# A macaron transformer block on one core per sequence: weights and first FFN in halves, attention order and four masked K copies by transfers

## The chip, the cores and the metric

One Trainium2 chip, 8 cores. Each core computes one of the 8 sequences by itself; the cores exchange nothing. The metric is the device time of the slowest core, in microseconds.

## What is computed

For x of shape (8, 256, 128), float32:

```
x = x + 0.5 * ffn(layernorm(x))
x = x + attention(layernorm(x))
x = x + 0.5 * ffn(layernorm(x))

ffn(x):   h = x @ W_exp + b_exp                 # 128 -> 512
          h = butterfly(h, up_weights)          # 9 stages of 2x2 mixes, strides 1, 2, ... 256
          h = gelu(h + up_bias)
          h = butterfly(h, down_weights)
          return h @ W_con + b_con + down_bias  # 512 -> 128

attention(x):  16 heads of 8 columns; Q, K, V = x @ W + b; causal softmax(Q K^T / sqrt(8)) V,
               every head's 8 columns times WO (8, 128), summed over the heads, + 16 * bO
```

Both FFNs use the same weights. gelu is the exact one.

## The kernel before

**Weights.** The butterflies are linear, so W_exp with its nine stages becomes one matrix WUP (128 by 512), and the down side one matrix WDN. The first seven stages stay within 128 hidden lanes. The host lays the stage weights out as tables (`TAB`), whose columns are first the up side (AT_UP), then both sides' coarse levels (AT_BOTH), then the down side's fine levels (from AT_DOWN = 232 of 352 columns on). DVE multiplies levels (`E_UP`, `E_BOTH`) and spreads them to four 128 by 128 matrices each, `M_FINE[0]` and `M_COARSE[0]`; POOL does the down side (`E_DOWN`, `M_FINE[1]` L368, `M_COARSE[1]` L373). PE multiplies M_FINE with WEXP (L855, "mid"), ScalarE and DVE copy the two halves of the result to `WMID` (L442, L652), PE multiplies with M_COARSE (L865, "fold"). The eighth stage is done by ScalarE (`PART`) and DVE (`UP7`, helper L657), the ninth by matmuls of UP7 with scaled identities `DIAG` (L433, L883), which give WUP, copied by ScalarE (L454). On the down side WCON is mixed to `DN8` and `DN7` (parts `PARTD` by ScalarE and POOL L380, L384, mixes by DVE), PE makes the product of M_COARSE[1] and M_FINE[1] (L872, `PROD_DOWN`) and folds DN7 with it (L914, "fold_down"), and ScalarE copies WDN (L478).

**Rows.** A core's 256 tokens are two halves u = 0, 1 of 128. LayerNorm: DVE takes moments (L593) and aggregates (L599), POOL the power -0.5 (`RS`, L345 or L350), DVE normalises (`XN`, L603), PE transposes (L880 or L849), ScalarE copies to `XNT`. An FFN is, by halves of the tokens and chunks of 128 hidden lanes, up (L895), gelu on ScalarE (L472) to `HT`, down (L904), and the residual on DVE (L703). up(0, 1, k) uses the PSUM bank of up(0, 0, k) and so waits for its gelu.

**Attention.** K and Q are made for heads 0 to 7 in two halves of the tokens (keys(0), queries(0), keys(1), queries(1)), and for heads 8 to 15 for all tokens (keys(2), queries(2)), then V (L1056). Each is split in a high and a low part in float32r: ScalarE writes the high part (L494, L496), DVE the low one (L716, L723; semaphores `k_low`, `q_low`). A head's keys are a masked copy `KM` of K that is zero outside that head's 8 rows of each half of the partitions. 4 of them are made by DVE and ScalarE in halves of the tokens, 2 (heads 4, 5) by ScalarE, and 10 (heads 6 to 15) by POOL (L408), in the order of the heads.

13 steps, listed in `STEPS`, run through units of (half of the queries, group of four heads). A step is: scores on PE (mask L971, then L974), maxima on DVE (L746), exps on ScalarE (L522, "exps(i)"), transposes on PE (L993), a copy on DVE (L756) or ScalarE (L532), and, when a unit is whole, the product with V (L1010), a copy (`OT`), a transpose (L1036), and division by the sum on DVE (`ZH`). Steps 0 to 2 need heads 0 to 3; step 3 heads 4 to 7; step 6 heads 8 to 11; step 7 heads 12 to 15 (queries of half 0), step 10 and later the same heads for half 1. The last two heads are projected by themselves (L1022, L1031), the others through `ZH`, a transpose (L1040), `ZT` and WO (L1047).

**Order.** Everything is written out by hand: five engine programs, each in order, tied by semaphores. SP issues the input transfers in the order TAB, WEXP, x, WCON, WQK, WV, ROW, WO and then the two outputs. PE fills waits with matmuls of a constant (`warm`, L843), whose counts are WARMUP = 10, WARM_LN = (7, 1, 4), WARM_END = (2, 3, 2).

Of the kernel before, what the change touches and what calls it, by code (L numbers as in the profile page):

```python
# [5 lines left out]
F32 = mybir.dt.float32  # L6
BF16 = mybir.dt.bfloat16
F32R = mybir.dt.float32r
ALU = mybir.AluOpType
# [20 lines left out]
for n, (u, g) in enumerate(UNITS):  # L30
# [6 lines left out]
         "gpsimd": [(h, BOTH) for h in (6, 7, 8, 9, 10, 11, 12, 13, 14, 15)]}  # L37
# [16 lines left out]
FOLD_AFTER = 6  # L54
WARMUP = 10
WARM_LN = (7, 1, 4)
# [60 lines left out]
def build(nc, x, tables, w_exp, w_con, w_qk, w_v, w_o, cols, rows, out):  # L117
    ctx = ExitStack()
    with ctx:
# [53 lines left out]
        ONES = nc.const_aps.tensor(1.0, [128, 512], BF16)  # L173
        DUMMY = sb("DUMMY", [128, 1])
# [23 lines left out]
        wexp_in = sem("wexp_in")  # L198
# [38 lines left out]
        partd7_ready = sem("partd7_ready")  # L237
# [17 lines left out]
        km_act = sem("km_act")  # L255
        v_ready = sem("v_ready")
# [7 lines left out]
        ot_ready = sem("ot_ready")  # L264
        ott_done = sem("ott_done")
# [31 lines left out]
        V_BANK = P[1]  # L297
# [22 lines left out]
        def _(pool):  # L320
# [18 lines left out]

            def rstd(n):  # L340
# [17 lines left out]
            pool.wait_ge(tab_in, 16)  # L358
            for n in range(1, FINE):
# [7 lines left out]
            pool.wait_ge(m_up_ready, 2)  # L367
# [3 lines left out]
            rstd(0)  # L371
# [3 lines left out]
                               IN_B[:, :].unsqueeze(1).unsqueeze(1).to_broadcast([128, C, NA, NB]), ALU.mult).then_inc(m_down_ready, 1)  # L375

# [5 lines left out]
            for n in range(2 * C // 2):  # L382
                pool.wait_ge(dn8_ready, 2 * (n // 2) + 1)
                pool.tensor_scalar(PARTD[:, 1, n, :], DN8[:, n // 2 * 2, :],  # L384
                                   COL[:, COL_DN7 + 4 * (n // 2) + n % 2:COL_DN7 + 4 * (n // 2) + n % 2 + 1],
                                   None, ALU.mult).then_inc(partd7_ready, 1)
# [12 lines left out]
            link(pool.memset(VS[:, :, :, :], 0.0))  # L399
            pool.memset(VS[:, :, :, DH:DH + 1], 1.0).then_inc(vs_zero, 1)  # L400
            link(pool.tensor_scalar(BOH[:, :], ROW[:, ROW_BO, :], float(H), None, ALU.mult))
            for u in range(U):
                add_bias(1, u, BOH[:, :])
# [6 lines left out]
            for h, halves in MASKS["gpsimd"]:  # L410
                masked_k(h, halves)
            for u in range(U):
                rstd_half(2, u)
# [4 lines left out]
        def _(act):  # L418
# [20 lines left out]
            diagonals(DIAGONALS)  # L439

            act.wait_ge(mid_done, 1)
            act.activation(WMID[:, 0:2, :].rearrange("p c e -> p (c e)"), MID_BANK[0][:, 0:2 * (D + 1)], ACT.Copy).then_inc(mid_act, 1)  # L442
            for nb in range(2):
# [47 lines left out]
            def high_parts(n):  # L491
                a, at = KQ_OF[n]
                act.wait_ge(qkv_done, 2 * n + 1)
                act.activation(KS[:, a, at], K_AT[n], ACT.Identity, bias=COL[:, COL_BK + a:COL_BK + a + 1]).then_inc(k_high, 1)  # L494
                act.wait_ge(qkv_done, 2 * n + 2)
                act.activation(QP[:, a, 0, at], Q_AT[n], ACT.Identity, bias=BQS[:, a:a + 1]).then_inc(q_high, 1)  # L496

            def masked_k(wanted):
# [3 lines left out]
                for h, halves in MASKS["scalar"]:  # L502
                    if halves == wanted:
# [4 lines left out]
            high_parts(0)  # L508
            copy_xnt(1, 1)
            masked_k((0,))  # L510
            high_parts(1)
            masked_k((1,))
            high_parts(2)
# [21 lines left out]
            def copy_zt(u):  # L535
                act.wait_ge(zt_done, u + 1)
                act.activation(ZT[0:Z_ROWS[u], u * 128:(u + 1) * 128], ZT_BANK[u][0:Z_ROWS[u], 0:128], ACT.Copy).then_inc(zt_ready, 1)

# [13 lines left out]
            for i in range(len(STEPS) + 1):  # L552
                if i < len(STEPS):
                    exps(i)
                if i == 0:
                    masked_k(BOTH)
# [19 lines left out]
        def _(dve):  # L576
# [43 lines left out]
            def both_level(n):  # L620
# [4 lines left out]
                if n > 1:  # L625
# [15 lines left out]
            dve.tensor_tensor(M_FINE[0][:, :, :, :],  # L641
                              E_UP[FINE - 2][:, :].rearrange("p (c b) -> p c b", c=C).unsqueeze(2).to_broadcast([128, C, NA, NB]),
                              IN_A[:, :].unsqueeze(1).unsqueeze(3).to_broadcast([128, C, NA, NB]), ALU.mult).then_inc(m_up_ready, 1)
            dve.wait_ge(e_both_ready, COARSE - 1)
            dve.tensor_tensor(M_COARSE[0][:, :, :, :],
                              E_BOTH[COARSE - 2][:, 0:C * NA].rearrange("p (c a) -> p c a", c=C).unsqueeze(3).to_broadcast([128, C, NA, NB]),
                              IN_B[:, :].unsqueeze(1).unsqueeze(1).to_broadcast([128, C, NA, NB]), ALU.mult).then_inc(m_up_ready, 1)
# [3 lines left out]
            dve.wait_ge(mid_done, 2)  # L651
            dve.tensor_copy(WMID[:, 2:4, :].rearrange("p c e -> p (c e)"), MID_BANK[1][:, 0:2 * (D + 1)]).then_inc(mid_dve, 1)  # L652
# [16 lines left out]

            dve.wait_ge(up7_ready, 4)  # L670
# [4 lines left out]
            bup = BUP[:, :].rearrange("p (a c) -> p c a", a=2)  # L675
            dve.wait_ge(bup_ready, 1)
            dve.tensor_tensor(bup, UPB8[:, :, :, 0], UPB8[:, :, :, 1], ALU.add).then_inc(bup_ready, 1)


            dve.wait_ge(wcon_in, 16)  # L680
            for nb in range(2):
                for cc in range(2):
                    if nb == 0:
                        dve.wait_ge(partd8_ready, cc + 1)
                    else:
                        dve.wait_ge(partd8_pool, cc + 1)
# [492 lines left out]
```

## Time and profile before

| | us |
|---|---|
| median of the runs | 58.39 (58.11 to 58.67) |
| the profiled execution | 58.52 |
| its span on the slowest core | 56.9 |
| spans of the others | 56.0 to 56.5 |

| engine | busy us | share of the span |
|---|---|---|
| PE (matmul) | 49.0 | 86% |
| PE (weight load) | 33.8 | 59% |
| ACT (ScalarE) | 36.6 | 64% |
| DVE | 35.1 | 62% |
| POOL | 26.6 | 47% |

A timeline row has the start and the duration in us, engine, line, operation, output<-inputs with shapes, the count, and in brackets the idle time ahead of it with what ended it. A merged row covers all its instructions; one matmul of float32 data shows as two matmul rows. In the chain a row is start, duration, and engine with output and line. The span runs from the first to the last instruction; the time of an execution is longer by what lies around it.

### The profile page before, as it was taken

Reading aid. Unit: us, or ns where it says so; the run is one execution under the profiler, and the core shown is the slowest. Engines: PE = TensorE matmul, PEld = TensorE weight load, DVE = VectorE, ACT = ScalarE, POOL = GpSimd, SP = SyncE. Lnnn points to the kernel's source line nnn. Section 1 sums busy time; section 2 is a strip of 40 time slices with the busy share of each in tenths; the row PEclk is TensorE's granted clock in tenths of the full one; section 3 lists DMA queues with packets and bytes.
Section 4 is the critical chain, followed back from the end, with each engine's and each line's share of the span. In section 5 each row is a group of like instructions: output and inputs, shape, how many; then the busy total and the mean of one; then the engine's idle time right before and its main releaser. Section 6 shows DMA issues by size and latency. Waiting matters only on the chain.

```text
span 56.9 us, 1469 instructions; the slowest of 8 cores (56.0 to 56.9 us)
## 1 busy us (share of the span) xinstructions
PE 49.0 (86%) x356; PEld 33.8 (59%) x356; DVE 35.1 (62%) x105; ACT 36.6 (64%) x108; POOL 26.6 (47%) x49
## 2 busy tenths in 40 slices
PE   2998579999999987998999959999979999599930
PEld 0331548498996264873767636876755765167920
DVE  0607767987307558969998917896779548620120
ACT  0917957569888159599999992896959711028800
POOL 3725168999795786665999940000000002280000
PEclk9999999999999999999999999999999999999999
DMA  0499793000000000000000000000000000000011
GB/s 0 91 209 139 190 346 126 9 6 0 0 6 12 0 6 0 0 0 0 0 0 0 0 0 12 0 0 0 0 6 12 0 0 0 0 0 6 0 46 46
DMA packets 1592, 1.80 MB, mean 32 GB/s; under 512 B 304, under 2 KB 1072, under 8 KB 1584
## 3 DMA queue, kind: packets, MB, share of 16 engines
q1 hardware_dynamic: 1440, 1.69, 12.6%
q8 instruction: 3, 0.05, 0.4%
q14 instruction: 5, 0.04, 0.2%
q10 hardware_dynamic: 144, 0.02, 0.2%
HBM read 1.58 MB, written 0.13 MB: 30 GB/s over the span
## 4 chain that ended last, share of the span: by engine, by line
PE 55%; POOL 11%; DMA 10%; issue 8%; DVE 7%; SPq 1%; ACT 1%; DVEq 0%; POOLq 0%; ACTq 0%
POOL KM L408 11%; DMA X<-x 10%; PE P L904 7%; PE P L895 7%; PE P L993 5%; PE P L974 5%; PE P L1010 4%; PE P L843 4%; PE P L883 4%; PE P L971 3%; PE P L914 2%; PE P L935 2%; PE P L872 2%; PE P L1036 1%; PE P L1047 1%
## 5 line engine op out<-in xcount | busy, mean ns | idle before, releaser
L522 ACT ACTIVATE PX<-P,NM 128x128 f32<-128x128 f32 (+1 forms) x32 | 11.1, 422 | 2.3 <-DVE NM L746 2.1
L843 PE MATMUL P<-const-bfloat16-1.0 128*128 128x512 bf16 x29 | 9.5, 465 | 1.1 <-PEq L1139 1.1
L350 POOL TENSOR_TENSOR RS<-MV,HALF 128x1 f32<-128x1 f32 x4 | 2.2, 558 | 16.6 <-DVE MV L599 16.6
L408 POOL TENSOR_SCALAR KM<-KS,HM 128x256 fp32r<-128x256 f32 x10 | 9.1, 930 | 1.8 <-DVE KS L716 1.8
L746 DVE TENSOR_REDUCE NM<-P 128x2 f32<-128x512 f32 (+2 forms) x13 | 8.3, 646 | 2.5 <-PE P L974 2.4
L974 PE MATMUL P<-KM,QP 128*128 128x512 f32 (+1 forms) x26 | 9.1, 435 | 0.0
L993 PE MATMUL P<-IDF,PX 128*128 128x128 f32 x48 | 7.5, 275 | 0.5 <-DVE PT L756 0.4
L993 PEld LDWEIGHTS P<-IDF,PX 128*128 128x128 f32 x48 | 5.6, 140 | 2.7 <-issue 1.9
L756 DVE COPY PT<-P 128x512 f32<-128x512 f32 (+1 forms) x9 | 5.6, 627 | 0.4 <-issue 0.4
L843 PEld LDWEIGHTS P<-const-bfloat16-1.0 128*128 128x128 bf16 x29 | 3.3, 117 | 4.3 <-issue 3.3
L472 ACT ACTIVATE HT<-P,BUP 128x128 f32<-128x128 f32 x16 | 4.8, 370 | 1.4 <-PE P L895 1.4
L971 PE MATMUL P<-MSK,IDB 128*128 128x256 bf16 (+2 forms) x13 | 3.9, 302 | 1.4 <-POOL KM L408 1.0
L895 PE MATMUL P<-XNT,WUP 128*128 128x128 f32 x32 | 4.5, 277 | 0.1
L974 PEld LDWEIGHTS P<-KM,QP 128*128 128x128 f32 x26 | 4.3, 193 | 0.2
L1010 PE MATMUL P<-PT,VS 128*32 128x128 f32 x88 | 4.3, 280 | 0.0
L895 PEld LDWEIGHTS P<-XNT,WUP 128*128 128x128 f32 x32 | 4.0, 192 | 0.6 <-issue 0.6
L904 PE MATMUL P<-WDN,HT 128*128 128x128 f32 x32 | 4.2, 278 | 0.1
L904 PEld LDWEIGHTS P<-WDN,HT 128*128 128x128 f32 x32 | 3.8, 191 | 0.3 <-issue 0.3
L603 DVE TENSOR_SCALAR XN<-X,MV,RS 128x128 f32<-128x128 f32 x6 | 2.7, 464 | 1.3 <-POOL RS L350 1.3
L433 ACT ACTIVATE DIAG<-IDF,COL 128x128 f32<-128x128 f32 x8 | 2.4, 387 | 1.6 <-DMA COL<-cols 1.6
L428 ACT ACTIVATE XNT<-P 128x128 f32<-128x128 f32 x4 | 1.1, 277 | 3.7 <-PE P L849 3.7
L971 PEld LDWEIGHTS P<-MSK,IDB 128*128 128x128 bf16 x13 | 1.3, 97 | 3.3 <-issue 3.3
(110 smaller groups left out, 90.0 us busy)
## 6 DMA issues: line engine op xcount, KB each, us to landing
WEXP<-w_exp SPq DMA_DIRECT2D x1, 258.0 KB, 3.8
WCON<-w_con SPq DMA_DIRECT2D x1, 256.0 KB, 5.5
WQK<-w_qk SPq DMA_DIRECT2D x1, 256.0 KB, 5.7
ROW<-rows SPq DMA_DIRECT2D x1, 256.0 KB, 6.7
TAB<-tables SPq DMA_DIRECT2D x1, 176.0 KB, 3.3
X<-x SPq DMA_DIRECT2D x1, 128.0 KB, 5.6
WO<-w_o SPq DMA_DIRECT2D x1, 128.0 KB, 6.5
out<-Y SPq DMA_DIRECT2D x2, 64.0 KB, 1.5
```

What stands on the lines that cost most here:

```text
L408: pool.tensor_scalar(KM[:, h, :], KS[:, h // HPS, :], HM[:, h % HPS:h % HPS + 1], None, ALU.mult).then_inc(km_pool, 1)
L472: act.activation(HT[:, c, u * 128:(u + 1) * 128], FFN_UP[n][k][:, 0:128], ACT.Gelu, bias=BUP[:, c:c + 1])\
L522: ins = act.activation(PX[:, i % 2, n * keys:(n + 1) * keys], S_BANK[i % 3][:, n * keys:(n + 1) * keys], ACT.Exp, bias=NM[:, i % 3, n:n + ...
L746: dve.tensor_reduce(NM[:, i % 3, 0:n], S_BANK[i % 3][:, 0:width(i)].rearrange("p (n k) -> p n k", n=n), AX.X, ALU.max, negate=True).then_i ...
L756: dve.tensor_copy(PT[:, i % PT_BUFS, 0:width(i) // 128, :], PT_BANK[i % 2][:, 0:width(i)].rearrange("p (n q) -> p n q", q=128)).then_inc(p ...
L843: pe.matmul(bank[:, :], ONES[:, 0:128], ONES, start=True, stop=True)
L895: pe.matmul(FFN_UP[n][k][:, 0:128], WUP[:, c * 128:(c + 1) * 128], XNT[:, u * 128:(u + 1) * 128], start=True, stop=True).then_inc(up_done, 1)
L904: ins = pe.matmul(FFN_DOWN[n][u][:, 0:D], HT[:, c, u * 128:(u + 1) * 128], WDN[:, c, :], start=k == 0, stop=k == C - 1)
L971: pe.matmul(by_tile[:, 1::2, :] if u else by_tile, IDB[:, :], MSK[:, 0:len(heads), :], start=True, stop=False, skip_group_check=True)
L974: ins = pe.matmul(ps[:, 0:width(i)], QP[:, a, part, u * 128:(u + 1) * 128], KM[:, HPG * g + heads.start:HPG * g + heads.stop, 0:(u + 1) * ...
L993: ins = pe.transpose(PT_BANK[i % 2][:, n * 128:(n + 1) * 128], PX[:, i % 2, n * 128:(n + 1) * 128], IDF[:, :])
L1010: ins = pe.matmul(OT_BANK[n % 3][quadrant(r), 0:128], VS[:, keys, HPG * g + r, :], PT[:, i % PT_BUFS, (r - heads.start) * (u + 1) + keys, ...
```

## The change

It has these parts.

- SP: TAB is loaded in two pieces and WEXP in two; x is issued fifth instead of third.
- M_FINE[0] and M_COARSE[0] are made in halves, PE's mid matmuls follow by halves; DVE copies WMID ahead of the moments; ScalarE makes six DIAG ahead of its WMID copy and two behind.
- POOL: VS is cleared at the start instead of behind RS of the second LayerNorm; RS of the first comes behind both M_DOWN; two of the four PARTD of the last down stage go to ScalarE (`part7`), one of them behind the first gelu.
- PE: the fourth DIAG matmul no longer stands behind the transposes; the down product is made in two pieces around them; fold_down(0) and fold_down(1) stand later among the up matmuls; the first FFN's down matmuls go chunks (0, 1) of both halves, then (2, 3) of both. The WDN copies go from ScalarE to DVE.
- Attention: keys for heads 8 to 15 and V are made per half ahead of step 0, V in another bank, and queries(2) behind step 0. WARM_LN becomes (7, 1, 2). ScalarE makes head 4's copy ahead of exps(0), and head 5's and the high part of queries(2) behind.
- Heads 12 to 15 of KM: ScalarE writes zeros over all of them, and SP copies for each head two blocks of 8 partitions by 1 KB from KS, after `k_low` 3. PE waits for all eight at step 7. POOL keeps heads 6 to 11 and does them ahead of the bias sums.
- End: the output copy of the unit before the last goes to ScalarE, the copy of ZT for half 0 to DVE; projected_z(0) stands behind the last head's product; POOL normalises half 0 for the last FFN.

```diff
...
-         "gpsimd": [(h, BOTH) for h in (6, 7, 8, 9, 10, 11, 12, 13, 14, 15)]}
+         "gpsimd": [(h, BOTH) for h in (6, 7, 8, 9, 10, 11)]}
+BY_DMA = range(12, 16)
+DMAS = 2 * len(BY_DMA)
...
+OT_ON_VECTOR = LAST - 2
 WARMUP = 10
-WARM_LN = (7, 1, 4)
+WARM_LN = (7, 1, 2)
...
-            sp.dma_start(TAB[:, :], tables).then_inc(tab_in, 16)
-            sp.dma_start(WEXP[:, :, :].rearrange("p c d -> p (c d)"), w_exp).then_inc(wexp_in, 16)
+            sp.dma_start(TAB[:, 0:AT_DOWN], tables[:, 0:AT_DOWN]).then_inc(tab_in, 16)
+            for n in range(2):
+                sp.dma_start(WEXP[:, 2 * n:2 * n + 2, :].rearrange("p c d -> p (c d)"),
+                             w_exp[:, n * 2 * (D + 1):(n + 1) * 2 * (D + 1)]).then_inc(wexp_in[n], 16)
+            sp.dma_start(TAB[:, AT_DOWN:TABLE], tables[:, AT_DOWN:TABLE]).then_inc(down_in, 16)
             sp.dma_start(X[0][:, :, :].rearrange("p u d -> p (u d)"), x).then_inc(x_in, 16)
...
+            sp.wait_ge(km_zero, 1)
+            sp.wait_ge(k_low, 3)
+            for h in BY_DMA:
+                for top in (0, HALF_ROWS):
+                    at = slice(top + h % HPS * DH, top + (h % HPS + 1) * DH)
+                    sp.dma_start(KM[at, h, :].bitcast(F32), KS[at, h // HPS, :].bitcast(F32)).then_inc(km_dma, 16)
...
+            rstd_half(2, 0)
+            pool.wait_ge(rs_ready, U * 2 + 1)
+            pool.tensor_scalar(XN[:, 0, :], X[2][:, 0, :], MV[:, 0, 0:1], RS[:, 0:1], ALU.subtract, ALU.mult).then_inc(xn_ready, 1)
+            rstd_half(2, 1)
...
-            for k in range(C):
-                gelu(0, 0, k)
-            copy_wdn(0)
-            for k in range(C):
-                if k == 2:
-                    copy_wdn(1)
-                gelu(0, 1, k)
+            gelu(0, 0, 0)
+            part7(1)
+            for k in range(1, C):
+                gelu(0, 0, k)
+            for k in range(C):
+                gelu(0, 1, k)
+            act.activation(BQS[:, :], COL[:, COL_BQ:COL_BQ + STACKS], ACT.Copy, scale=SCALE).then_inc(biases_ready, 1)
             act.activation(DUMMY[:, :], HALF[:, 0:1], ACT.Exp)
+            for h in BY_DMA[::2]:
+                ins = act.activation(KM[:, h:h + 2, :].rearrange("p h s -> p (h s)"), ZEROS, ACT.Copy)
+            ins.then_inc(km_zero, 1)
...
-            high_parts(2)
+            high_k(2)
+            masked_k(BOTH, (4,))
...
+            dve.wait_ge(mid_done, 2)
+            dve.tensor_copy(WMID[:, 2:4, :].rearrange("p c e -> p (c e)"), MID_BANK[1][:, 0:2 * (D + 1)]).then_inc(mid_dve, 1)
             dve.wait_ge(x_in, 16)
             for u in range(U):
                 moments(0, u)
-            dve.wait_ge(mid_done, 2)
-            dve.tensor_copy(WMID[:, 2:4, :].rearrange("p c e -> p (c e)"), MID_BANK[1][:, 0:2 * (D + 1)]).then_inc(mid_dve, 1)
...
+            for nb in range(2):
+                dve.wait_ge(wdn_done, nb + 1)
+                dve.tensor_scalar(WDN[:, 2 * nb:2 * nb + 2, :].rearrange("p c e -> p (c e)"), WDN_BANK[nb][:, 0:2 * D],
+                                  0.5, None, ALU.mult).then_inc(wdn_ready, 1)
...
-            product_down()
+            for u in range(U):
+                for c in (2 * u, 2 * u + 1):
+                    ins = product_down(c)
+                pe.wait_ge(xn_ready, u + 1)
+                pe.transpose(P[4][:, u * 128:(u + 1) * 128], XN[:, u, :], IDF[:, :]).then_inc(xnt_done, 1)
+            ins.then_inc(prod_down_done, 1)
...
-            fold_down(0)
             for k in range(C):
                 if k == 2:
-                    fold_down(1)
+                    fold_down(0)
                 up(0, 1, k)
-
-            for u in range(U):
-                for k in range(C):
-                    down(0, u, k)
+            fold_down(1)
+
+            for ks in ((0, 1), (2, 3)):
+                for u in range(U):
+                    for k in ks:
+                        down(0, u, k)
...
             transposed_x(1, 1)
+            keys_second(0)
+            values(0)
             warm(WARM_LN[2])
             pe.wait_ge(xnt_ready, U + 2)
             keys(1).then_inc(qkv_done, 1)
             queries(1).then_inc(qkv_done, 1)
+            keys_second(1).then_inc(qkv_done, 1)
+            values(1).then_inc(qkv_done, 1)
...
+                if HPG * g + heads.start == BY_DMA[0]:
+                    pe.wait_ge(km_dma, 16 * DMAS)
...
             pv_head(before)
             transposed_o(LAST - 2)
+            pv_head(last)
             projected_z(0)
-            pv_head(last)
             transposed_o(LAST - 1)
...
```

## Rows read from the trace of the kernel before

**Rows 1.** The page's first line.
```profile
span 56.9 us, 1469 instructions; the slowest of 8 cores (56.0 to 56.9 us)
```

**Rows 2.** The chain that ended last: start, duration, what.
```profile
1.50 0.43 SPq L307
...
1.98 5.57 DMA X<-x
...
27.10 6.33 POOL KM L408 x7
```

**Rows 3.** Timeline of PE in the attention.
```profile
27.18 0.38 PE L971 MATMUL P<-MSK,IDB 128*128 128x512 bf16 x1 [0.27 <-POOL KM L408]
...
32.23 0.64 PE L1010 MATMUL P<-PT,VS 128*32 128x128 f32 x16
33.57 0.38 PE L971 MATMUL P<-MSK,IDB 128*128 128x512 bf16 x1 [0.70 <-POOL KM L408]
```

**Rows 4.** Timeline of DVE, first FFN to the end.
```profile
7.63 0.49 DVE L593 BATCH_NORM_STATS2 ST<-X 128x6 f32<-128x128 f32 x2 [0.84 <-DMA X<-x]
8.04 0.41 DVE L652 COPY WMID<-P 128x258 f32<-128x258 f32 x1
...
8.69 0.61 DVE L657 SCALAR_TENSOR_TENSOR UP<-P,COL,PART 128x129 f32<-128x129 f32 x2
9.62 0.61 DVE L657 SCALAR_TENSOR_TENSOR UP<-P,COL,PART 128x129 f32<-128x129 f32 x2 [0.32 <-ACT PART L424]
...
17.00 0.29 DVE L703 TENSOR_TENSOR X<-XB,P 128x128 f32<-128x128 f32 x1 [2.05 <-PE P L904]
...
18.86 0.34 DVE L603 TENSOR_SCALAR XN<-X,MV,RS 128x128 f32<-128x128 f32 x1
19.74 0.87 DVE L603 TENSOR_SCALAR XN<-X,MV,RS 128x128 f32<-128x128 f32 x1 [0.55 <-POOL RS L350]
...
23.92 0.68 DVE L746 TENSOR_REDUCE NM<-P 128x4 f32<-128x512 f32 x1
...
49.04 0.33 DVE L603 TENSOR_SCALAR XN<-X,MV,RS 128x128 f32<-128x128 f32 x1
```

**Rows 5.** Timeline of PE in the first stage.
```profile
8.60 0.68 PE L865 MATMUL P<-WMID,M_COARSE_UP 128*128 128x129 f32 x4 [0.26 <-DVE WMID L652]
...
11.29 0.67 PE L883 MATMUL P<-DIAG,UP 128*128 128x256 f32 x2
...
12.69 1.06 PE L895 MATMUL P<-XNT,WUP 128*128 128x128 f32 x8
...
15.84 1.95 PE L904 MATMUL P<-WDN,HT 128*128 128x128 f32 x16
```

**Rows 6.** Timeline of ACT up to the first exps.
```profile
9.15 0.63 ACT L424 ACTIVATE PART<-P,COL 128x129 f32<-128x129 f32 x2 [0.32 <-PE P L865]
...
13.45 1.13 ACT L472 ACTIVATE HT<-P,BUP 128x128 f32<-128x128 f32 x4
...
19.74 0.28 ACT L428 ACTIVATE XNT<-P 128x128 f32<-128x128 f32 x1 [1.42 <-PE P L849]
...
24.20 0.47 ACT L494 ACTIVATE KS<-P,COL 128x256 fp32r<-128x256 f32 x1 [0.34 <-PE P L935]
...
25.01 1.13 ACT L522 ACTIVATE PX<-P,NM 128x128 f32<-128x128 f32 x4
26.00 0.93 ACT L504 ACTIVATE KM<-KS,HM 128x256 fp32r<-128x256 f32 x2
```

**Rows 7.** Timeline of POOL.
```profile
9.44 1.06 POOL L373 TENSOR_TENSOR M_COARSE_DOWN<-E_BOTH,IN_B 128x512 f32<-128x512 f32 x1
...
19.58 0.95 POOL L399 MEMSET VS<- 128x1024 f32 x1
...
48.05 0.57 POOL L350 TENSOR_TENSOR RS<-MV,HALF 128x1 f32<-128x1 f32 x1 [14.62 <-DVE MV L599]
```

**Rows 8.** Transfers by issuing line: size, median us from issue to landing.
```profile
ROW<-rows SPq DMA_DIRECT2D x1, 256.0 KB, 6.7
...
out<-Y SPq DMA_DIRECT2D x2, 64.0 KB, 1.5
```

More of the change, by code:

```diff
@@ L255, in build @@
         km_act = sem("km_act")
+        km_zero = sem("km_zero")
+        km_dma = sem("km_dma")
         v_ready = sem("v_ready")
@@ L381, in _ @@
                                    None, ALU.mult).then_inc(partd8_pool, 1)
[L382 to L386, printed above, removed]
+            for nb in range(2):
+                pool.wait_ge(dn8_ready, 2 * nb + 1)
+                pool.tensor_scalar(PARTD[:, 1, 2 * nb, :], DN8[:, 2 * nb, :], COL[:, COL_DN7 + 4 * nb:COL_DN7 + 4 * nb + 1],
+                                   None, ALU.mult).then_inc(partd7_pool, 1)
             pool.wait_ge(rows_in, 16)
@@ L502, in masked_k @@
                 for h, halves in MASKS["scalar"]:
-                    if halves == wanted:
+                    if halves == wanted and h in heads:
                         act.activation(KM[:, h, at], KS[:, 0, at], ACT.Copy, scale=HM[:, h:h + 1]).then_inc(km_act, 1)
@@ L810, in _ @@
                     maxima(i + 1)
-            copy_ot(LAST - 2)
+            rows = slice(0, QUAD * UNIT_HEADS[OT_ON_VECTOR])
+            dve.wait_ge(ott_done, OT_ON_VECTOR - 1)
+            dve.wait_ge(pv_done, OT_ON_VECTOR + 1)
+            dve.tensor_copy(OT[rows, OT_ON_VECTOR % 2, :], OT_BANK[OT_ON_VECTOR % 3][rows, 0:128]).then_inc(ot_dve, 1)
             copy_p(len(STEPS) - 1)
-            copy_ot(LAST - 1)
+            dve.wait_ge(zt_done, 1)
+            dve.tensor_copy(ZT[0:Z_ROWS[0], 0:128], ZT_BANK[0][0:Z_ROWS[0], 0:128]).then_inc(zt_ready, 1)
             dve.wait_ge(exp_done, len(STEPS))
@@ L831, in _ @@
             moments(2, 1)
-            normalise(2, 0)
             aggregate(2, 1)
@@ L866, in _, with product_down @@
                   .then_inc(fold_done, 1)
[L868 removed]
+            def product_down(c):
                 pe.wait_ge(m_down_ready, 2)
[L871 to L874 removed]
+                return pe.matmul(PROD_DOWN_BANK[:, c * 128:(c + 1) * 128], M_COARSE[1][:, c, :, :].rearrange("p a b -> p (a b)"),
+                                 M_FINE[1][:, c, :, :].rearrange("p a b -> p (a b)"), start=True, stop=True)
             for k, (half, cc) in enumerate((half, cc) for half in range(2) for cc in range(2)):
[L877 to L880 removed]
                 pe.wait_ge(diag_ready, 2 * k + 2)
@@ L939, in queries, with keys_second, values @@
                 return pe.matmul(Q_AT[n], WQS[:, a, :], XNT[:, at], start=True, stop=True)
+            def keys_second(u):
+                at = slice(u * 128, (u + 1) * 128)
+                return pe.matmul(K_AT[2][:, at], WQK[:, 2 * STACKS - 1, :], XNT[:, at], start=True, stop=True)
+            def values(u):
+                return pe.matmul(V_AT[:, u * D:(u + 1) * D], XNT[:, u * 128:(u + 1) * 128], WV[:, :], start=True, stop=True)
             warm(WARM_LN[0])
@@ L990, in transposed_p @@
                     pe.wait_ge(k_low, 3)
+                else:
+                    pe.wait_ge(v_ready, 1)
                 pe.wait_ge(exp_done, i + 1)
@@ L1052, in _ @@
                 if i == 0:
-                    keys(2).then_inc(qkv_done, 1)
                     queries(2).then_inc(qkv_done, 1)
-                    for u in range(U):
-                        ins = pe.matmul(V_BANK[:, u * D:(u + 1) * D], XNT[:, u * 128:(u + 1) * 128], WV[:, :], start=True, stop=True)
-                    ins.then_inc(qkv_done, 1)
                 if i >= 2:
```

171 lines of the change are left out of this document (88 added, 83 removed).

## The prediction

> **What bounds the kernel now.** I read the page's first lines, then the chain that ended last, then the timelines of the engines where the chain changes engine. The profiled execution took 58.52 us and its slowest core has a span of 56.9 us, the others down to 56.0 [rows 1]. So 1.62 us lie around the span, and the median shown (58.39) is 0.13 below this execution. TensorE's granted clock stands at full in every slice.
>
> The chain [rows 2] begins with the transfer of x, which lands at 7.54 on this core (5.57 us after issue); DVE waits for it [rows 4] in front of the copy of WMID that the second half of the fold needs. From there to 17.8 it is mostly PE (the first down projection's 16 matmul rows last). In the attention the largest piece is POOL: seven masked K copies, 6.33 us, 0.90 each. The PE rows [rows 3] put a price on that: step 3's scores start at 27.18, and from there PE is without a gap to 32.87, then idle 0.70 until 33.57, waiting for the last copies of heads 12 to 15. POOL's 6.33 us are therefore worth 0.70 us of time, not 6.33. After 33.57 the chain is PE almost to the end.
>
> **Weights and first FFN.** Call e the end of the fourth UP7, U the first row of up(0,0,0), D the start of the first residual. Before: UP7 starts at 8.69 and 9.62 in pairs of 0.61, so e = 10.23; U = 12.69; D = 17.00 [rows 4, 5].
>
> Gain up to U. DVE copies WMID ahead of the moments; with the halves of M_FINE PE can deliver it by about 7.1 instead of 7.47, so the copy (0.41) ends near 7.66, about when x lands. Moments (0.49 for both), aggregates, and then UP7 starts at 8.4 instead of 8.69, four in a row at 0.27: e = 8.4 + 0.81 + 0.35 = 9.55. ScalarE's third PART starts 0.55 behind the fold's third matmul (9.15 behind 8.60), which can now start at 7.8, so it is ready at 8.7, in time [rows 5, 6]. Then PE's order: the fourth WUP matmul (0.50 from 11.29 to the next instruction), two products (0.45, four matmul rows at 0.11), a transpose (0.15), two products, a transpose; XNT's copy starts 0.4 behind that last start and takes 0.38: U = e + 0.12 + 0.50 + 0.45 + 0.15 + 0.45 + 0.4 + 0.5 = e + 2.6. Before it was e + 2.46 although it waited for XN. So U = 12.15 with x as it landed, a gain of 0.5. POOL now makes both M_DOWN (1.06 for one, from about 6.95) ahead of RS, which it finished before the second, at 9.44 [rows 7]; RS ends near 9.75 now, still ahead of its use by transposes at 10.7 and 11.3.
>
> x is now issued fifth, 2 x 0.48 later [rows 2]. The bytes ahead of it are the same and it landed long after its issue, so I take 0.2 us later (bounds 0 and 0.95). That falls on e in full: U = 12.35.
>
> Loss after U. Before, gelus ran from 13.45 at 0.28 each [rows 6], with the fold of WDN ahead of up(0,1), so that no up matmul waited for its bank. Now ScalarE first does part7(0) (0.3), PROD_DOWN (0.5 to the next), one gelu from U + 0.6, part7(1) (0.3), and the second gelu from U + 1.2, done at U + 1.54. PE's up(0,1,1) waits for that bank and everything queued behind it on PE waits too: fold_down(0), up(0,1,2), up(0,1,3), fold_down(1). Counting from U + 1.64: 0.23 + 0.48 + 0.45 + 0.48 gives the first down matmul at U + 3.28; before, U + 3.15 (15.84). The down matmuls cost 0.112 per row as before, but are interleaved over both halves of the tokens: half 0 ends after 12 of 16 rows (1.34) instead of 8 (0.90). So half 0 ends at U + 4.62 against U + 4.05, 0.57 later, and half 1 only 0.13 later. The next LayerNorm hangs on half 0: its residual, statistics, RS and XN follow D by 1.86 [rows 4], and the seven filler matmuls were sized to it. So at the first transpose of LayerNorm 2: +0.57 - 0.34 = +0.23; I take 0.2 us later, between 0.5 earlier (the U gain with no loss) and 0.6 later (loss with x at its late bound). The WDN copies on DVE cost under 0.68 each (a 512-column read of PSUM) and are ready at U + 2.95 and U + 3.85, ahead of their use.
>
> **Keys, queries, values.** The memset of VS moves off POOL's 19.58. There DVE's normalise took 0.87 against 0.34 for its twin [rows 4, 7]. ScalarE reaches the second XNT copy only behind K's and Q's of half 0, and PE's own queue was filled until 20.76, so the 0.5 us saved ends in front of these and I price it at 0 (bounds 0 and 0.5). The Trainium skill, page "SBUF — State Buffer", section "Who interferes with whom", says that a DVE tensor_scalar in a two-port mode and a GpSimd instruction lock each other out for a whole instruction; these two rows agree, and by the rule the gain would be the same 0.5 ahead of the same wait.
>
> ScalarE's two zeroing instructions of 512 columns fall behind its table load, where it idled 1.42 before XNT [rows 6]. Two copies of 256 columns took 0.93, so two of 512 take between that and 1.86: hidden up to 1.42, at most 0.4 late; the fixed part makes 1.2 the likelier. Two filler matmuls (0.22 each) are replaced by keys_second(0) and values(0): no change at keys(1). Then K for heads 8 to 15 is ready before ScalarE asks: its idle 0.34 goes [rows 6], the second query copy (0.37) leaves the front of exps(0), one masked copy (0.45) comes in, but exps(0) still waits for the maxima, which end at 24.60 [rows 4]. So exps(0) starts at 24.7 instead of 25.01. Behind it ScalarE does one masked copy and the query copy, the same work as two masked copies before: exps(1) starts 0.3 earlier. Step 3 no longer waits for the last masked copy, but step 1's transposes wait for exps(1), so what is kept is 0.3 (bounds 0.1 and 0.9, the latter the whole shift of the scores of step 3).
>
> **The copies of heads 12 to 15.** DVE finishes the low half of K at 25.3 (0.7 earlier, since values are ready). SP then issues 8 transfers of 8 KB at 0.48 [rows 2]: the last at 28.7. Landing is not shown for such a transfer. The nearest row is the output's, 1.5 us with idle queues; the farthest ROW's, 6.7 under full queues [rows 8]. With 1.5 the last is there at 30.2. POOL's four remaining copies (0.90 each) end near 29. Step 7 would start where PE ends, 32.87 - 0.3 = 32.57, with 2.4 us to spare. PE was held there by POOL alone, and what follows step 7 on ScalarE and DVE waits for its scores, so nothing else is late next. The 0.70 us go whole. The Trainium skill, page "DMA: Bandwidth & Descriptors", section "Anatomy of one DMA", gives about 2 us of fixed time for a transfer; an estimate by it is 30.7, which changes nothing; no row of before has such a transfer.
>
> **The end.** The output copies change engine (three, about 0.3 each, between the same waits) and one matmul group changes places with another on a PE queue without gaps: 0 (bounds -0.2 and +0.2). POOL normalises half 0 itself: RS 48.05 to 48.62, about 0.17 for its own semaphore, then 0.57 to 0.90 for 128 columns, against XN on DVE ending at 49.37 [rows 4, 7]: 49.36 to 49.69, so 0 to 0.3 late; nearest the short end, I take 0.
>
> **Sum.** +0.2 - 0.3 - 0.70 + 0 = -0.8. Against its own execution 58.52 - 0.8 = 57.7; against the median 57.6.
>
> **Rivals.**
> A. The first stage gains rather than loses, because gelus or PE run tighter than my queue, and half 0 is 0.3 us earlier: -1.3, 57.1. For it: U is earlier by my own count. Against it: 12 rows instead of 8 before half 0 is done.
> B. x lands 0.95 late on the slowest core, 0.75 more than counted, all of it on e: 57.6 + 0.75 = 58.35. For it: on this core DVE already waited 0.84 for x. Against it: bytes, not the issue, seem to set its landing.
> C. The other side: transfers take the place of POOL. If the last lands later than 33.5, 4.8 us after its issue at 28.7, step 7 starts later than before and each further us is lost whole. At 6.7 it lands at 35.4, 1.8 after 33.57: 58.39 + 1.8 = 60.2. For it: x took 5.6 us and ROW 6.7. Against it: those ran with all queues full and 64 to 256 KB; here the queues are empty.
> D. The change does not do all it says: part of PE's gap comes back behind ScalarE or DVE, which follow PE more closely once step 7 is early, and only half of the 0.70 is kept: 58.0.
>
> **How the numbers follow.** Forecast 0.50, A 0.25, D 0.10, B 0.10, C 0.05. Range: the terms' bounds around the forecast with A and B taken in, 57.0 to 58.4. A measurement tells about 2% from no change, 1.17 us, so faster means below 57.22. A and a sixth of the forecast's spread give 0.31 faster; C and little else slower, 0.05; 0.64 within.
>
> **What would show it.** The scores of step 7 directly behind PE's previous matmul, with no wait for POOL or a transfer; the eight transfers issued from about 25.4 on and 1.5 to 2 us each. exps(1) 0.3 earlier relative to LayerNorm 2's transpose. up(0,0,0) earlier by 0.3 to 0.5, but the first residual 0.2 later. XN of half 1 at 0.34. It is wrong if the first residual is earlier by 0.3 or more, if a gap stands in front of step 7, or if the end from step 7 on is not the same length (23.3 us) within 0.3.

## The result, and the profile after

The changed kernel took 58.95 us (median; 58.53 to 59.36) beside 58.88 (58.11 to 59.45) for the one before on the same chip; the ratio is 1.0098, 95% interval 1.0056 to 1.0139. Some executions fall in a slower state in which the cores of one die, or all of them, take longer; every ratio here is taken from executions outside it, and so is not the ratio of the medians. The change is about 0.6 us slower, where 0.8 us of gain was forecast: that is too little to be called slower at 2%, but the interval leaves out no change. The profiled execution took 59.02 us (58.52 before).

I count the stages on every core from these events: the first UP7 on DVE, U (first row of up(0,0,0) on PE), D (first residual), T (first transpose of LayerNorm 2), S3 and S7 (scores of steps 3 and 7), L (last LayerNorm, transpose of half 0), Y (last residual). A distance that is the same on all cores belongs to the program; one that differs belongs to the transfers. "Alike" means within 0.03 on the cores; the times carry 0.01 of rounding.

| | before | after | difference |
|---|---|---|---|
| first UP7, median core | 8.36 | 8.62 | +0.26 |
| U | 11.92 | 13.12 | +1.20 |
| D - U (all cores alike) | 4.31 | 4.98 | +0.67 |
| T - D (alike) | 2.34 | 2.34 | 0 |
| S3 - T (alike) | 7.85 | 6.97 | -0.88 |
| S7 - T (alike) | 14.23 | 12.81 | -1.42 |
| Y - S7 (alike) | 21.18 | 21.36 | +0.18 |
| Y | 53.98 | 54.62 | +0.64 |

Everything behind T gained 1.24 us, more than the 1.0 forecast. Everything ahead of it lost 1.88, where 0.2 was forecast. The page's first line and SP's row of transfers, which answer to [rows 1, 8]:

```profile
span 57.5 us, 1489 instructions; the slowest of 8 cores (56.7 to 57.5 us)
...
WEXP<-w_exp SPq DMA_DIRECT2D x2, 129.0 KB, 3.1
...
X<-x SPq DMA_DIRECT2D x1, 128.0 KB, 5.2
```

The timeline of the slowest core (core 2) from SP's first issue to the first residual, SP and POOL first, then DVE, PE:

```profile
1.50 0.89 SPq L318 DMA_DIRECT2D WEXP<-w_exp  x2
2.43 0.43 SPq L320 DMA_DIRECT2D TAB<-tables  x1
2.91 0.43 SPq L321 DMA_DIRECT2D X<-x  x1
...
7.45 0.22 POOL L385 TENSOR_TENSOR E_DOWN<-TAB 128x16 f32<-128x16 f32 x1 [3.12 <-DMA TAB<-tables]
...
8.77 1.05 POOL L390 TENSOR_TENSOR M_FINE_DOWN<-E_DOWN,IN_A 128x512 f32<-128x512 f32 x1 [0.27 <-POOL E_DOWN L385]
9.78 1.06 POOL L394 TENSOR_TENSOR M_COARSE_DOWN<-E_BOTH,IN_B 128x512 f32<-128x512 f32 x1
10.80 0.71 POOL L367 TENSOR_TENSOR RS<-MV,HALF 128x2 f32<-128x2 f32 x1
...
7.00 0.43 DVE L680 COPY WMID<-P 128x258 f32<-128x258 f32 x1 [1.35 <-PE P L895]
8.24 0.49 DVE L622 BATCH_NORM_STATS2 ST<-X 128x6 f32<-128x128 f32 x2 [0.81 <-DMA X<-x]
...
9.15 1.13 DVE L688 SCALAR_TENSOR_TENSOR UP<-P,COL,PART 128x129 f32<-128x129 f32 x4
11.63 0.60 DVE L632 TENSOR_SCALAR XN<-X,MV,RS 128x128 f32<-128x128 f32 x2 [1.35 <-POOL RS L367]
...
17.31 0.42 DVE L738 TENSOR_SCALAR WDN<-P 128x256 f32<-128x256 f32 x1 [0.47 <-PE P L953]
18.75 0.29 DVE L745 TENSOR_TENSOR X<-XB,P 128x128 f32<-128x128 f32 x1 [1.02 <-PE P L943]
...
9.65 1.96 PE L917 MATMUL P<-DIAG,UP 128*128 128x256 f32 x8 [1.39 <-DVE UP L688]
11.45 0.61 PE L911 MATMUL P<-M_FINE_DOWN,M_COARSE_DOWN 128*128 128x128 f32 x4
12.12 0.30 PE L925 MATMUL P<-IDF,XN 128*128 128x128 f32 x1
12.26 0.67 PE L911 MATMUL P<-M_FINE_DOWN,M_COARSE_DOWN 128*128 128x128 f32 x4
12.77 0.27 PE L925 MATMUL P<-IDF,XN 128*128 128x128 f32 x1
13.77 2.07 PE L934 MATMUL P<-XNT,WUP 128*128 128x128 f32 x12 [0.73 <-ACT XNT L485]
...
17.04 2.06 PE L943 MATMUL P<-WDN,HT 128*128 128x128 f32 x16
```

Read it from two sides. From the tables: TAB's second piece is issued at 2.43 and POOL waits for it until 7.45, 5.0 us, about as long as x takes. Before, POOL began E_DOWN at 3.6 to 4.5; now at 6.65 to 7.45. Behind it on POOL stand E_DOWN, M_FINE, M_COARSE and only then RS, so DVE waits 1.35 for RS in front of XN. On all eight cores XN starts 4.18 after E_DOWN's start and U follows it by 6.32, to within 0.01; that stretch holds one pair of products, which stands between the two transposes. From DVE: the four UP7 come in one row, 0.26 apart, but PE's eight DIAG rows take 1.96 (0.49 per matmul), so PE is through at 11.45, 2.30 after the first UP7 and 1.17 after the end of the last (10.28), not one matmul behind it. By this second side alone U would follow the first UP7 by 4.30, as experiment 2 shows (before: 3.55 on six cores, 3.80 and 4.01 on the others). U is the later of the two sums: here that is POOL's on all eight cores, with PE's 0.05 to 0.94 earlier.

In the attention (PE, then POOL and SP) the wait of [rows 3] is gone, and PE's rows stand back to back in front of step 7:

```profile
33.32 0.64 PE L1065 MATMUL P<-PT,VS 128*32 128x128 f32 x16
33.90 0.39 PE L1024 MATMUL P<-MSK,IDB 128*128 128x512 bf16 x1
...
25.31 5.51 POOL L424 TENSOR_SCALAR KM<-KS,HM 128x256 fp32r<-128x256 f32 x6 [3.92 <-DVE KS L758]
...
27.11 5.45 SPq L332 DMA_DIRECT2D KM<-KS  x8
```

The eight issues take 0.68 each, not 0.48. The last begins at 31.93 and its data was there by 33.90, so it landed in at most 2.0 us.

### The profile page after: what moved, and what is told of

The parts are those of the page before. It is cut to its first block, busy times and chain, and to the rows that moved or that the text cites. A ratio compares the mean times of both kernels' runs of the same rounds, so it can differ in the third digit from the quotient of the medians.

```text
span 57.5 us, 1489 instructions; the slowest of 8 cores (56.7 to 57.5 us)
## 1 busy us (share of the span) xinstructions
PE 48.3 (84%) x356; PEld 33.9 (59%) x356; DVE 34.2 (60%) x108; ACT 37.5 (65%) x110; POOL 22.8 (40%) x44
## 4 chain that ended last, share of the span: by engine, by line
PE 55%; DVE 10%; DMA 9%; issue 9%; ACT 6%; SPq 3%; POOL 2%; DVEq 1%; ACTq 0%; POOLq 0%
PE P L1048 9%; DMA X<-x 9%; PE P L934 8%; PE P L1027 7%; PE P L1065 7%; PE P L943 6%; PE P L917 3%; PE P L1024 3%; PE P L1094 2%; ACT KS L519 2%; DVE ST L622 2%; ACT KM L532 2%; PE P L911 2%; PE P L953 2%; PE P L1077 2%
## 5 line engine op out<-in xcount | busy, mean ns | idle before, releaser
L882 PE MATMUL P<-const-bfloat16-1.0 128*128 128x512 bf16 x27 | 8.9, 465 | 1.1 <-PEq L1194 1.1
L424 POOL TENSOR_SCALAR KM<-KS,HM 128x256 fp32r<-128x256 f32 x6 | 5.5, 932 | 3.9 <-DVE KS L758 3.9
L632 DVE TENSOR_SCALAR XN<-X,MV,RS 128x128 f32<-128x128 f32 x5 | 1.7, 354 | 2.7 <-POOL RS L372 1.4
L917 PE MATMUL P<-DIAG,UP 128*128 128x256 f32 x8 | 2.0, 388 | 1.4 <-DVE UP L688 1.4
L1065 PEld LDWEIGHTS P<-PT,VS 128*32 128x32 f32 x88 | 2.2, 108 | 1.4 <-issue 1.4
```

The costliest lines, as they stand in the source:

```text
L424: pool.tensor_scalar(KM[:, h, :], KS[:, h // HPS, :], HM[:, h % HPS:h % HPS + 1], None, ALU.mult).then_inc(km_pool, 1)
L882: pe.matmul(bank[:, :], ONES[:, 0:128], ONES, start=True, stop=True)
L1065: ins = pe.matmul(OT_BANK[n % 3][quadrant(r), 0:128], VS[:, keys, HPG * g + r, :], PT[:, i % PT_BUFS, (r - heads.start) * (u + 1) + keys, ...
```

## Experiments

**1. Which part loses? Three kernels from before.** `e2_first` has the first-stage part alone, `e3_attn` the attention part alone, `e1_attn_end` the attention part and the end.

> The kernel before with the attention and end parts of the change only (first stage as before). Theory 1 (the change as a whole is slower because its first stage is late, and the attention gains): from LayerNorm 2's transpose to the last output the changed kernel takes 34.17 us against 35.41, so this one is 1.24 us faster than before, ratio 0.979, with the transpose at 18.4 to 18.9 as before. Theory 2 (the attention gained only because the late first stage left its helpers more time): less than half of that, ratio 0.99 or more, with step 7 or step 3 waiting again.

> The kernel before with the first-stage part of the change only. Theory 1: LayerNorm 2's transpose near 20.4 instead of 18.6 on a typical core, XN of the first LayerNorm 4.18 us behind the first E_DOWN on every core; ratio 1.03. If the two parts are not additive (theory 2), below 1.02.

> As e1 but with the end of before as well: only the attention part. Theory 1: the end lost 0.25 us up to the last LayerNorm's transpose (step 7 to that transpose 16.2 against 15.94), because POOL's normalise took 0.81 us; so this is 0.15 to 0.25 us faster than e1, ratio 0.975. If the end's copies and their order gained something that the normalise hid, this one is slower than e1.

Ratios to before: first stage 1.0298 (1.0218 to 1.0379), attention 0.9864 (0.9771 to 0.9958), attention and end 0.9917 (0.9857 to 0.9977). In `e2_first` T lies at 20.2 to 21.0 (median 20.39, before 18.57) with D - U 4.99. From T to step 7 the stretch is as long as before (S7 - T 14.23), and from there to the last residual it is even 0.18 shorter: the first stage holds the whole loss. The end part costs: Y - S7 is 21.10 without it (`e3_attn`), 21.43 with it (`e1_attn_end`). But the parts don't add (+1.7 and -0.5 us against +0.6 for both), and one distance shows a stall of its own: T - D is 2.63 to 2.66 in `e1_attn_end` and `e3_attn`, against 2.34 before and after.

**2. The split transfers.** `e4_whole` is after with TAB and WEXP each in one transfer and x third again:

```diff
-sp.dma_start(TAB[:, 0:AT_DOWN], tables[:, 0:AT_DOWN]).then_inc(tab_in, 16)
-for n in range(2): ...
-sp.dma_start(TAB[:, AT_DOWN:TABLE], ...).then_inc(down_in, 16)
+sp.dma_start(TAB[:, :], tables).then_inc(tab_in, 16)
+sp.dma_start(WEXP[...], w_exp).then_inc(wexp_in[0], 16)
```

> The changed kernel with TAB and WEXP in one transfer each and x third, all else as changed. Theory 1 (POOL's chain that starts when the second piece of TAB lands, and ends in RS, sets the first LayerNorm): E_DOWN starts near 4 instead of 6.7 to 7.4, XN is no longer 4.18 behind it but waits for DVE, up(0,0,0) comes 0.6 to 0.8 earlier, ratio 0.985 to 0.99 to the changed kernel. Theory 3 (PE's queue order, products ahead of the transposes, is what makes it late): up(0,0,0) stays 4.3 behind the first UP7, and the gain is only what x's earlier landing gives, 0.3 us at most.

> The changed kernel with the second piece of TAB issued second instead of fourth (still in two pieces, x still fifth). Theory 1 (its landing, 5 us after issue behind WEXP, sets XN): E_DOWN starts before 5.5, XN no longer follows it by 4.18, and up(0,0,0) is 4.30 behind the first UP7 as in e4. If splitting as such is what costs (more packets), E_DOWN still starts at 6 or later.

`e4_whole`: ratio to before 1.0024 (0.9985 to 1.0063), so about 0.7% better than after; the two intervals overlap by a hair. PE and POOL of core 2:

```profile
8.61 1.97 PE L914 MATMUL P<-DIAG,UP 128*128 128x256 f32 x8 [0.98 <-DVE UP L685]
10.41 0.61 PE L908 MATMUL P<-M_FINE_DOWN,M_COARSE_DOWN 128*128 128x128 f32 x4
10.85 0.27 PE L922 MATMUL P<-IDF,XN 128*128 128x128 f32 x1
...
12.41 1.53 PE L931 MATMUL P<-XNT,WUP 128*128 128x128 f32 x10 [0.73 <-ACT XNT L482]
...
4.29 0.24 POOL L382 TENSOR_TENSOR E_DOWN<-TAB 128x16 f32<-128x16 f32 x1
```

E_DOWN is back at 4.3 and XN waits for it no longer, yet U - UP7 is 4.30 to 4.32 on every core: PE's order holds it. U's median is 12.76 against 13.12, in one execution each. `e8_down_second` (TAB's second piece issued second) ran once, in 59.99 us: E_DOWN begins at 4.3 to 5.7, but the first UP7 at 8.7 to 10.3 (after: 8.05 to 9.34). The piece is early and what was issued behind it is late. These are two orders out of many, and this one ran once, so it is not shown that no order has both.

**3. PE's order.** `e7_transposes` is `e4_whole` with both transposes directly behind the WUP matmuls and the down product, in one piece, behind them.

> e4 (transfers as before) with PE doing both transposes directly behind the four WUP matmuls and the four products behind them. Theory 3: in e4 up(0,0,0) started 4.30 us behind the first UP7 on every core, because two pairs of products stand ahead of the last transpose; here 3.65. If ScalarE's queue sets it instead, it stays above 4.1.

```profile
9.30 1.97 PE L916 MATMUL P<-DIAG,UP 128*128 128x256 f32 x8 [0.48 <-DVE UP L685]
11.10 0.38 PE L922 MATMUL P<-IDF,XN 128*128 128x128 f32 x2
11.32 1.06 PE L909 MATMUL P<-M_FINE_DOWN,M_COARSE_DOWN 128*128 128x128 f32 x8
12.27 1.66 PE L931 MATMUL P<-XNT,WUP 128*128 128x128 f32 x10
```

On PE of core 2 the wait for XNT is gone. U - UP7 is 3.47 on all eight cores, and D follows the first UP7 by 8.50 instead of 9.29, so 0.79 of the 0.83 gained reaches the first residual. One execution took 57.42 beside one of 59.54 for before. The same order together with the split transfers was not tried.

**4. The down side.** `e5_interleave` is after with the first FFN's down matmuls half by half as before; `e6_down` is after with the whole down part of before (PARTD, DN mixes, folds, WDN copies, order of the down matmuls).

```diff
-for ks in ((0, 1), (2, 3)):
-    for u in range(U):
-        for k in ks:
+for u in range(U):
+    for k in range(C):
             down(0, u, k)
```

> The changed kernel with the first FFN's down matmuls in the order of before (half 0 whole, then half 1). Theory 1: the interleave alone costs half 0 the 4 matmul rows of 0.112: from the first row of up(0,0,0) to the first residual 4.98 us becomes 4.53. Rival: the second copy of WDN (at 17.31 to 17.73, 0.7 behind the first down matmul) would then hold PE, and the residual comes only 0.1 to 0.2 earlier.

> The changed kernel with the whole down part of the first FFN as before (all four last PARTD on POOL, WDN copied by ScalarE, folds and down matmuls in the old order), everything else as changed. Theory 1 (the 0.67 us lost after up(0,0,0) is this part and nothing else): 4.98 becomes 4.31. Rival: since down folding now competes with the late product, a part stays, 4.5 or more.

D - U fell only from 4.98 to 4.90 in `e5_interleave`. Its PE rows (core 0) say why:

```profile
13.86 2.08 PE L934 MATMUL P<-XNT,WUP 128*128 128x128 f32 x12 [0.73 <-ACT XNT L485]
...
17.13 0.63 PE L943 MATMUL P<-WDN,HT 128*128 128x128 f32 x4
17.97 1.58 PE L943 MATMUL P<-WDN,HT 128*128 128x128 f32 x12 [0.21 <-DVE WDN L738]
```

PE does four rows and then waits for WDN's second half, which comes from fold_down(1) and its copy. The interleave fills just that wait. What costs, by the rows, is that fold_down(1) stands behind all of up(0,1): in after on core 2 it starts at U + 2.82, with PE busy ahead of it, while its last input from DVE was there at U + 1.93 (15.70). No run moves it alone. In `e6_down`, which takes the whole part back, D - U is 4.28 on core 0, where U is latest (14.61), as before the change. Elsewhere it is up to 4.95, but D is E_DOWN's start + 11.23 to 11.26 on all eight cores: POOL's PARTD, all four its own again, hang on the late tables too. That these tables are not what holds D in after is told by `e4_whole`, where D - U is 4.98 with the tables early.

**5. The transfers of heads 12 to 15, and POOL's normalise.** `e11_pool_masks` is after with POOL making these four copies (no zeroing, no transfers); `e12_xn_dve` is after with XN of the last LayerNorm's half 0 on DVE again.

> The changed kernel with heads 12 to 15 masked by POOL again and without the zeroing and the eight transfers. The prediction's 0.70 us: step 7 waits for POOL, whose eight copies from k_low on take 7.2 us, and comes 0.7 to 1.0 later relative to LayerNorm 2's transpose (12.8 becomes 13.5 to 13.8). If the attention's gain came from the other reorderings alone, step 7 stays within 0.2.

> The changed kernel with the last LayerNorm of half 0 normalised by DVE again, the end's other edits kept. If POOL's normalise (0.81 us against 0.33) is the end's whole loss, step 7 to the last transpose of half 0 goes from 16.2 to 15.95 us and the last output 0.2 to 0.35 earlier; if the moved copies lose it, it stays at 16.2.

```profile
33.19 0.64 PE L1054 MATMUL P<-PT,VS 128*32 128x128 f32 x16
34.49 0.38 PE L1013 MATMUL P<-MSK,IDB 128*128 128x512 bf16 x1 [0.66 <-POOL KM L418]
```

These are PE's rows of `e11_pool_masks` (core 2): the gap is back, and S7 - T is 13.52 on the cores against 12.81. The transfers, with the zeroing that they need, are worth 0.71 us at step 7, and 0.85 up to the last residual (Y - T 35.02 against 34.17).

In `e12_xn_dve` L - S7 is 16.26, in after 16.21, in `e3_attn` 15.95. So POOL's normalise costs nothing (RS at 48.42, XN 49.17 to 49.97 on core 2), and the 0.3 of the end belongs to the copies and the exchanged matmul groups. In `e12_xn_dve` and in after alike PE stops ahead of the last projection; PE of after, core 2:

```profile
47.34 0.29 PE L1098 MATMUL P<-IDF,ZH 128*112 128x128 f32 x1 [0.28 <-DVE ZH L812]
47.47 0.60 PE L882 MATMUL P<-const-bfloat16-1.0 128*128 128x512 bf16 x2
48.44 0.46 PE L1105 MATMUL P<-WO,ZT 112*128 112x128 f32 x2 [0.36 <-ACT ZT L595]
```

projected_z(1) starts at S7 + 14.54 here, at S7 + 14.23 before (47.80, S7 33.57). Which of the three copies or the exchange does it was not tried.

`e5_interleave`, `e6_down`, `e11_pool_masks` and `e12_xn_dve` ran once each (59.02, 59.86, 59.82 and 59.41 us), which is too little to compare times by; what is read from them are distances on the cores.

**6. The stall of 0.31.** `e9_best` combines the first stage of `e7_transposes` and the attention part with before's down part and before's end. `e10_boh` is `e9_best` with one POOL instruction moved; `e13_attn_boh` makes the same move in `e3_attn`:

```diff
 link(pool.tensor_tensor(BY[:, :], ROW[:, ROW_BCON, :], ROW[:, ROW_BDOWN, :], ALU.add))
+link(pool.tensor_scalar(BOH[:, :], ROW[:, ROW_BO, :], float(H), None, ALU.mult))
...
 for h, halves in MASKS["gpsimd"]:
     masked_k(h, halves)
-link(pool.tensor_scalar(BOH[:, :], ROW[:, ROW_BO, :], float(H), None, ALU.mult))
```

> A candidate from the parts that gained: the attention part of the change, the end of before, transfers as before, M matrices in halves with WMID copied ahead of the moments, RS, the down part and its queues as before, and both transposes and then the products behind the four WUP matmuls. By the rows so far: first UP7 0.9 behind x's statistics, up(0,0,0) 3.5 behind it, the first residual 4.31 behind that, then 34.4 to the last output (34.06 from LayerNorm 2's transpose, which comes 2.34 or 2.65 later): 1.3 to 1.6 us faster than before, ratio 0.975. Rival: with RS and products in POOL's old order the transposes wait for M_DOWN or XN, and up(0,0,0) is 4 us behind UP7: ratio 0.985.

> e9 with one POOL instruction (16 times bO) moved from the attention to the idle time of the first FFN. In e1, e3 and e6 POOL's RS of the second LayerNorm started 0.5 us behind its moments' aggregate although POOL was idle, in before and in the changed kernel 0.15 behind; the transpose follows the residual by 2.65 instead of 2.34. If that depends on where in POOL's program RS stands (the stream of its instructions), moving one instruction ahead of it shifts or removes it and this kernel is 0.3 us faster than e9. If it is a wait for work (the zeroing on ScalarE, VS), nothing changes.

> Before with the attention part of the change (its keys, queries and values, POOL's six masks, the eight transfers; first stage and end as before), and with POOL's multiplication of bO by 16 moved from behind its masked copies to behind BY, ahead of RS of the second LayerNorm. My theory of the 0.31 us that RS of the second LayerNorm took longer in all kernels that combine the attention part with the down part of before: a stall at that place of POOL's instruction stream, gone when one instruction is moved ahead of it. Then from the first residual to the first transpose of LayerNorm 2 2.34 us (2.65 without the move), from there to the last residual 34.06 as without the move (before 35.4), so 1.3 to 1.4 us faster than before: ratio 0.977 (0.970 to 0.983). Rival 1: the 0.31 belongs to the attention part itself (what SP, ScalarE or DVE do at that time), then 2.65 stays and the ratio is 0.982 to 0.986 as in the kernel without the move. Rival 2: the move helps there but the multiplication now holds up WQS behind it on POOL; then queries(0) of the attention and all behind it are 0.1 to 0.3 later.

T - D was 2.65 in `e9_best`, and in `e6_down` as well, and is 2.34 in both others on all cores. DVE and POOL of `e3_attn`, core 0, then the same of `e13_attn_boh`, core 0:

```profile
17.49 0.20 DVE L622 BATCH_NORM_AGGREGATE MV<-ST 128x2 f32<-128x9 f32 x1
...
18.17 1.16 POOL L365 TENSOR_TENSOR RS<-MV,HALF 128x1 f32<-128x1 f32 x2 [0.96 <-DVE MV L622]
```

```profile
16.92 0.20 DVE L622 BATCH_NORM_AGGREGATE MV<-ST 128x2 f32<-128x9 f32 x1
...
17.27 0.57 POOL L365 TENSOR_TENSOR RS<-MV,HALF 128x1 f32<-128x1 f32 x1
```

RS starts 0.68 behind the aggregate's start in the first, with POOL idle, and 0.35 in the second. That POOL idled is not the reason: in after it idled 2.35 ahead of the same RS, which started 0.35 behind its aggregate (19.89 behind 19.54). `e13_attn_boh` took 57.70 us (56.80 to 58.02) beside 59.13 (58.46 to 60.19): ratio 0.9687 (0.9603 to 0.9771). The kernel is before with the attention part alone and this move, and of the kernels that ran often enough for an interval it has the lowest ratio, a little below the forecast of 0.970 to 0.983. From T to Y it needs 34.05 (35.41 before), which accounts for 1.36 us or 2.3%; the interval reaches from 2.3% to 4.0%, so what it leads by beyond that is not explained. The executions that can be compared are 57.81, 58.05 and 58.26 for `e9_best` and 57.78, 57.79 and 57.96 for `e10_boh`, beside a single one of 58.18 for before, so neither gain is established, and the ratio of 0.975 that was expected of `e9_best` did not come. Its forecast missed at the first residual: D - U is 5.22 (4.31 expected). In `e10_boh` U - UP7 is 3.51 but D follows the first UP7 by 8.73 (before at least 7.87): the earlier weights of the up side buy nothing while the down side is late.

## Why the prediction was wrong, by its steps

- **"U = e + 2.6 ... So U = 12.15", plus 0.2 for x: the step that failed.** Of it, "the fourth WUP matmul (0.50 from 11.29 to the next instruction)" counted one matmul behind e, so PE was to be through 0.62 after e. It was through 1.17 after e (11.45 against 10.28). With the UP7 0.26 apart, PE is the slower of the two, four times 0.49 from the first UP7 on. The terms behind it held: 1.95 in the sum, 2.00 in `e4_whole` (10.41 to 12.41). So U - UP7 is at least 4.30 where the sum makes 3.75; `e7_transposes` shows 3.47 when the products no longer stand ahead of the transposes. The comparison with before was off as well: the 4.01 of the profiled core stood on one core, and six had 3.55.
- **"RS ends near 9.75 now, still ahead of its use": failed too.** I kept POOL's start of the down tables at its place of before and did not ask when their own transfer lands. RS ended at 11.5 on the slowest core, and POOL's chain is what sets U in the end on all eight cores. Undoing the split and the place of x, with PE's order kept, gave back 0.36 us of U and 0.7% of the time (`e4_whole`). The two faults stand one behind the other: the median U came 1.20 later, where I had 0.34 earlier. Of that, 0.26 is the later UP7 and about 0.75 is what PE's order costs by itself; POOL's chain adds the rest, more on the cores where TAB came late.
- **x "0.2 us later":** too small on the core that set the end: it landed at 8.16 against 7.54 on the slowest core before. On six other cores the statistics simply follow DVE's WMID copy. The first UP7, 8.6 with the 0.2, was a median of 8.62, and 9.15 on the slowest core.
- **Loss after U, 0.57: the size held (0.67), the cause only in part.** PE's first down row came at U + 3.27 (predicted 3.28), and half 0 does end after 12 rows. But I charged the interleave for it, and taking it back gives only 0.08 (`e5_interleave`): half by half, PE would need WDN's second half after four rows, and that is ready only at U + 3.96. I had that time (U + 3.85) and did not set it against the order of before.
- **Attention helpers, 0.3: mis-sized, 0.71.** `e11_pool_masks` has S7 - T at 13.52 against 14.23 without the transfers' help. All of it was inside my bounds (0.9), and the place was wrong as well: 0.22 falls ahead of the first scores, which I had priced at 0. In `e2_first` PE waits 0.47 there for DVE's two masked copies (0.74 for the pair), beside which POOL adds the biases; in after, with these moved, the pair takes 0.48 and the wait is gone. XN's 0.87 also became 0.35, as forecast. The Trainium skill, page "SBUF — State Buffer", section "Who interferes with whom", says that a DVE instruction in a two-port mode and a GpSimd instruction block each other for a whole instruction; both pairs of rows agree with it. DVE, POOL and PE of `e2_first`, then DVE and PE of after, core 2 of each:

```profile
22.68 0.74 DVE L749 TENSOR_SCALAR KM<-KS,HM 128x128 fp32r<-128x128 f32 x2
22.48 0.87 POOL L361 TENSOR_TENSOR XB<-X,BOH 128x128 f32<-128x128 f32 x2 [0.21 <-POOL BOH L405]
23.68 0.38 PE L989 MATMUL P<-MSK,IDB 128*128 128x512 bf16 x1 [0.47 <-DVE KM L749]
...
23.60 0.48 DVE L774 TENSOR_SCALAR KM<-KS,HM 128x128 fp32r<-128x128 f32 x2
24.38 0.38 PE L1024 MATMUL P<-MSK,IDB 128*128 128x512 bf16 x1
```

- **Step 7, 0.70: right**, 0.71 by `e11_pool_masks`, with no wait in front of it. Issues were slower than taken (0.68), so that the last began only 2.0 us ahead of step 7, and the landing within that; rival C did not come.
- **The end, 0:** right for POOL's normalise, wrong for the moved copies and exchanged matmul groups, +0.27 to the last LayerNorm (my upper bound was 0.2), of which 0.09 comes back behind it.
- **The range** ended at 58.4, since my largest loss ahead of T was 0.6, or 0.95 by rival B. No rival had the first stage 1.9 later; B had the nearest mechanism, a late landing, on the wrong transfer.

**Why the parts don't add.** 0.31 of it is the stall: it sits in RS, on the path, in `e1_attn_end` and `e3_attn`, and not in after. In after POOL starts its first masked copy 0.50 behind the end of DVE's K (25.31 behind 24.81), in `e13_attn_boh` 0.17 behind (22.36 behind 22.19 on core 0), so a like delay sits there, off the path. It even helps: DVE's two masked copies at that place take 0.47 in after and 0.62 in `e13_attn_boh`, and exps(0) starts 5.17 instead of 5.32 behind T. That the delay depends on which instruction stands where in POOL's program is shown by the two kernels that move one. The traces hold one clue more. They have an 8 KB transfer in this stretch on the queue that the page lists as "q14 instruction". In the four kernels with the late RS it starts 0.62 to 0.92 behind RS's start on every core. In after it starts 0.60 to 0.86 behind the late masked copy. In the two kernels with the move it comes 0.43 to 0.68 ahead of RS. So the late instruction is each time the one just ahead of a load of instructions, and moving one instruction moved both; that the load is the cause was not tried by itself. The rest of the sum is inside the intervals.

## What to carry to other kernels

Splitting a transfer is a promise about its second piece: look up who waits for that piece, and behind which transfers it now queues. When producers are brought together, recount the consumer from the first of them, since it becomes the limit. And price a moved wait against all inputs of the next step: a late second input can make the order of the first one free.

## What the runs showed of the hardware

- A 60 KB piece issued fourth, at 2.43 us, was used 4.2 to 5.0 us after its issue (E_DOWN at 6.65 to 7.45), although the whole table of 176 KB, issued first, took 3.3.
- SP needed 0.68 us for each issue of 8 blocks from SBUF to SBUF, against 0.43 to 0.48 for the input transfers; the last of these landed in at most 2.0 us, issue included. The Trainium skill, page "DMA: Bandwidth & Descriptors", section "Anatomy of one DMA", gives about 2 us as the fixed time of a transfer that GpSimd issues. These were issued by SP, and the trace only bounds them from above.
- A POOL instruction was about 0.3 us late in some programs with its input ready and the engine idle, and the delay went when one instruction was moved ahead of it (T - D 2.65 and 2.34). Each time an 8 KB load of instructions started 0.6 to 0.9 us behind the start of the late instruction.
- PE took 0.49 us for each float32 matmul of 256 columns, back to back (eight rows in 1.96).
- POOL's 128x128 tensor_scalar (XN) took 0.80 us, DVE's 0.33 to 0.35.
